# A graph layer on one core: node rows gathered during attention, a longer one-hot ring, and the expert weights placed in used rows

**Profiler page.** The page is one execution under the profiler, slowest core; times in us unless marked ns, Lnnn a source line. Parts: engine busy times, 40 slices in busy tenths (PEclk is TensorE's granted clock), DMA queues, the critical chain, the costliest instruction groups (busy, mean ns, idle before and its releaser), DMA issues.

```text
span 1557.7 us, 36917 instructions
## 1 busy us (share of the span) xinstructions
PE 1355.2 (87%) x9886; PEld 1200.4 (77%) x9886; DVE 1201.2 (77%) x4175; ACT 656.7 (42%) x1382; POOL 660.7 (42%) x841
## 2 busy tenths in 40 slices
PE   0679988998799568999999999999999999992995
PEld 0567777776678458999999998999998999991774
DVE  6979998995699656778877777877787877772774
ACT  0133334333344334444444444444444444441673
POOL 4779999986455571112111121121121111122676
PEclk9989999999899878999999999999999999995998
DMA  9930000001100120000000000000000000008561
GB/s 192 260 82 20 20 20 20 21 21 30 31 0 0 31 86 21 9 7 7 7 13 7 7 7 7 7 13 7 7 7 7 7 10 10 7 7 178 158 183 45
DMA packets 65973, 61.45 MB, mean 39 GB/s; under 512 B 22684, under 2 KB 60564, under 8 KB 65935
## 3 DMA queue, kind: packets, MB, share of 16 engines
q1 hardware_dynamic: 53199, 41.20, 11.1%
q0 software_dynamic: 12736, 19.80, 4.3%
HBM read 30.97 MB, written 34.04 MB: 42 GB/s over the span
## 4 chain that ended last, share of the span: by engine, by line
PE 56%; DVE 2%; issue 1%; DMA 1%; POOL 1%; ACT 0%; DVEq 0%; POOLq 0%; ACTq 0%
PE ps L850 20%; PE ps L851 19%; PE ps L840 9%; PE ps L972 3%; PE ps L981 2%; PE ps L962 2%; PE ps L870 1%; DVE x_sb L1167 1%; PE ps L860 1%; DMA tokens_in<-x_sb,slot_u 1%; POOL out L585 0%; DVE cr L1164 0%; DVE cm L1162 0%; PE ps L881 0%; DMA raw<-y_table,wix 0%
## 5 line engine op out<-in xcount | busy, mean ns | idle before, releaser
L850 PE MATMUL ps<-y_hi,cnt_T 128*126 128x258 f32 x2600 | 708.7, 305 | 46.9 <-DVE x_sb L1167 23.8
L851 PE MATMUL ps<-y_lo,cnt_T 128*126 128x256 f32 x2600 | 654.0, 283 | 0.0
L669 ACT CAST cnt_T<-ps 128x512 fp32r<-128x512 f32 x650 | 379.5, 588 | 436.1 <-PE ps L840 433.4
L850 PEld LDWEIGHTS ps<-y_hi,cnt_T 128*126 128x126 f32 x2600 | 495.0, 190 | 64.0 <-DVE x_sb L1167 31.5
L851 PEld LDWEIGHTS ps<-y_lo,cnt_T 128*126 128x126 f32 x2600 | 494.2, 190 | 0.0
L1153 DVE TENSOR_SCALAR oht<-iota_b,routed 128x128 bf16<-128x128 bf16 x1300 | 341.9, 263 | 99.1 <-PE ps L840 75.1
L1155 DVE TENSOR_SCALAR ohs<-iota_b,routed 128x256 bf16<-128x256 bf16 x1300 | 377.4, 291 | 0.2 <-issue 0.2
L840 PE MATMUL ps<-ohs,oht 128*128 128x256 bf16 x1300 | 253.9, 280 | 8.2 <-DVE ohs L1155 8.2
L743 PEld LDWEIGHTS ps<-vals,ohr 128*128 128x128 bf16 x832 | 82.5, 149 | 55.1 <-issue 42.9
L743 PE MATMUL ps<-vals,ohr 128*128 128x50 bf16 x832 | 92.0, 281 | 36.1 <-DVE ohr L1062 36.1
L560 POOL DMA_INDIRECT tokens_in<-x_sb,slot_u x50 | 63.5, 1271 | 125.6 <-DVE slot_u L1235 98.9
(11 more groups left out here) (195 smaller groups left out, 2198.2 us busy)
## 6 DMA issues: line engine op xcount, KB each, us to landing
tokens_in<-nobody SPq DMA_DIRECT2D x2, 5200.0 KB, 42.1
xs<-tokens_in SPq DMA_DIRECT2D x40, 260.0 KB, 2.8
y_table<-yz SPq DMA_DIRECT2D x50, 125.0 KB
x_sb<-in_x SPq DMA_DIRECT2D x1, 5600.0 KB
w_sb<-in_w SPq DMA_DIRECT2D x1, 2048.0 KB, 19.3
out<-ys,xs POOLq DMA_INDIRECT x80
raw<-y_table,wix POOLq DMA_INDIRECT x52, 2.8
tokens_in<-x_sb,slot_u POOLq DMA_INDIRECT x50, 4.0
```

Source lines behind the costliest of these rows:

```text
L669: act.copy(cnt_T[par][:].rearrange("p t h n -> p (t h n)"), ps[:, par, :]).then_inc(a_cn, 1)
L850: pe.matmul(ps[0:NB + 1, 2 + h, 0:D + 2], w, y_hi[:, g, :], start=(first and t == 0), stop=False)
L851: mm = pe.matmul(ps[0:NB + 1, 2 + h, 0:D], w, y_lo[:, g, :], start=False, stop=(last and t == 1))
```

**Timings so far.**

| What | us |
|---|---|
| median of 3 runs (lowest, highest) | 1561.23 (1559.27, 1562.95) |
| the profiled execution: time / span | 1560.0 / 1557.7 |
| TensorE busy / VectorE / ScalarE / GpSimd | 1355.2 / 1201.2 / 656.7 / 660.7 |
| first gather issued by GpSimd | 383.96 |
| first exponential of the attention loop done on ScalarE | 392.65 |
| first query addition (L445) begins on GpSimd | 400.43 |
| a step of the attention loop (start to start of VectorE's reciprocal, 482.99 to 487.61) | 4.62 |
| query addition on GpSimd (L445) in a step | 1.24 |
| issue of one gather (mean of L462), and the gap to the next | 1.02, 0.30 |
| last attention addition (L451) ends | 524.16 |
| first count matmul of the first block (L840) | 529.6 |
| first means added to `x_sb` (L1167), which ends the first block | 600.5 |
| in the first block, for a pair: VectorE's four one-hots, from 528.76 to the low parts at 529.49 | 0.73 |
| low part of one window on VectorE (median of L1145) | 0.416 |
| for a pair on ScalarE: two casts `y_hi`, one copy `cnt_T` | 0.71, 0.59 |
| TensorE busy from 680 to 720, of 40 us | 38.96 |
| the last block's means added | 1404.30 |
| first load of sorted tokens (`xs`) issued | 1431.96 |

**Task.**

```python
# x: 6250 nodes x 256, 106,250 edges (src, dst) sorted by dst; xn = layernorm(x)
agg  = segment_sum(xn[src'], dst')            # rows of the neighbours, summed by node
gnn  = xn @ W1.T + b1 + agg / max(cnt, 1) @ W2.T + b2
q, k = elu(xn @ Wq.T) + 1, elu(xn @ Wk.T) + 1 # 8 heads of 32
attn = (q @ (k.T @ v)) / max(q @ k_sum, 1e-6) # linear attention
x    = x + gnn + attn @ Wproj.T + bproj
xf   = layernorm(x)
idx  = argmax(xf @ router_w.T + router_b)     # one of 32 experts
x    = x + relu(relu(xf @ w1[idx] + b1[idx]) @ w2[idx] + b2[idx])
```

**Change tried.**

- All 52 windows are gathered inside the attention loop, two a step, behind that step's query addition, and straight into `y_raw`, which lies where the low parts will be: the low part of a window is later written over its raw rows. The buffers of the routing stage lie in the same memory, so the gathers begin once routing is over. With that the ring of 12 and its waits go.
- In the first block VectorE makes the low parts of the even windows and GpSimd those of the odd ones.
- The ring of one-hots has 8 + 2 buffers in place of 4 + 2.
- The columns of slots that the one-hots compare with are copied once a block into a fixed place (`cols`); before, each comparison addressed them through a register.
- The expert weights go into rows of `y_lo` that the last block has used. `w2`, with b2 as its last row and b1 as its last column joined on the host, is loaded from pair 17 of the last block on; `w1`, laid out on the host in the order of its place, at the end of that block. The separate loads of b1 and b2, the memset and the copy of b1 go.

```diff
-RING = 4
+RING = 8
...
-RAW = 12
+WL = 8
...
-        raw = sb("raw", [128, RAW, D])[:]
-        wix = sb("wix", [128, RAW // 4, 4], U32)[:]
+        cols = sb("cols", [128, 2, NG])
...
+        routing = ExitStack()
+
+        def rt(name, shape, dt=F32):
+            return routing.enter_context(nc.sbuf_tensor(name, shape, dt))[:]
+
+
+        blk, vs, vd, rank = (rt(n, [128, EC], BF16) for n in ("blk", "vs", "vd", "rank"))
...
+        hm0 = rt("hm0", [128, 128])
+        routing.close()
+        y_raw = routing.enter_context(nc.sbuf_tensor("y_raw", [128, NG, D], F32))[:]
+        routing.close()
+        y_lo = sb("y_lo", [128, NG, D], F32R)[:]
...
-        y_lo = pb("y_lo", [128, NG, D], F32R)
...
-        w1_sb = pb("w1_sb", [128, 2, NE, H])
-        w2_sb = pb("w2_sb", [H + 1, NE, D + 1])
-        b1_sb = pb("b1_sb", [H, NE])
+        flat = y_raw.rearrange("p g d -> p (g d)")
+        w2_sb = flat[0:H + 1, 0:NE * (D + 1)].rearrange("p (e d) -> p e d", d=D + 1)
+        w1_sb = flat[:, W1_AT * D:W1_AT * D + 2 * NE * H].rearrange("p (c e h) -> p c e h", c=2, h=H)
...
-            sp.wait_ge(x1_ready, 1)
-            for c in range(2):
-                sp.dma_start(w1_sb[:, c], w1[:, c * 128:(c + 1) * 128].rearrange("e p h -> p e h")).then_inc(s_ew, 16)
-            sp.dma_start(w2_sb[0:H, :, 0:D], w2.rearrange("e h d -> h e d")).then_inc(s_ew, 16)
-            sp.dma_start(w2_sb[H:H + 1, :, 0:D], b2.rearrange("e d -> () e d")).then_inc(s_ew, 16)
-            sp.dma_start(b1_sb[:], b1).then_inc(s_ew, 16)
+            fast = sp.value_load(fits[0:1, 0:1], min_val=0, max_val=1)
+            with sp.If(fast == 1):
+                sp.wait_ge(pe_d, (NI - 1) * QP + (W1_AT + 1) // 2)
+            with sp.If(fast == 0):
+                sp.wait_ge(x1_ready, 1)
+            sp.dma_start(w2_sb, w2).then_inc(s_ew, 16)
+            with sp.If(fast == 1):
+                sp.wait_ge(pe_d, NI * QP)
+            sp.dma_start(w1_sb, w1).then_inc(s_ew, 16)
...
-            def windows(r, place):
-
-                j = r * (RAW // 4) + place
-                wait(gp, w_in[place], r * 64)
-                gp.tensor_copy(wix[:, place, :], window_ix[:, bass.ds(j * 4, 4)]).then_inc(w_ix, 1)
-                gp.wait_ge(w_ix, j + 1)
-                for k in range(4):
-                    wait(gp, v_lo, j * 4 + (k + 1 - RAW))
-                    gp.sem_inc(alone_gp, 1)
-                    gp.indirect_dma_start(raw[:, place * 4 + k, :], None, y_table,
-                                          bass.IndirectOffsetOnAxis(ap=wix[:, place, k:k + 1], axis=0)).then_inc(w_in[place], 16)
+            def window(g):
+
+                gp.sem_inc(alone_gp, 1)
+                gp.indirect_dma_start(y_raw[:, g, :], None, y_table,
+                                      bass.IndirectOffsetOnAxis(ap=window_ix[:, g:g + 1], axis=0)).then_inc(w_in[g // WL], 16)
 
             gp.wait_ge(v_base, NS)
-            with gp.If(gp.value_load(fits[0:1, 0:1], min_val=0, max_val=1) == 1):
-                for place in range(RAW // 4):
-                    windows(0, place)
-            run(gp, G, [(0, q_add), (4, add_attention)], peel=6)
+            gp.wait_ge(v_m, 1)
+            gp.wait_ge(a_rv, NG)
+            fast = gp.value_load(fits[0:1, 0:1], min_val=0, max_val=1)
+            with gp.If(fast == 1):
+                for step in range(G + 4):
+                    if step < G:
+                        q_add(step, step % 2)
+                    for g in range(step * 2, min(step * 2 + 2, NG)):
+                        window(g)
+                    if step >= 4:
+                        add_attention(step - 4, step % 2)
+            with gp.If(fast == 0):
+                run(gp, G, [(0, q_add), (4, add_attention)], peel=6)
...
-                with gp.Fori(1, NG // RAW) as r:
-                    for place in range(RAW // 4):
-                        windows(r, place)
-                for place in range(NG % RAW // 4):
-                    windows(NG // RAW, place)
+                for q in range(QP):
+                    g = 2 * q + 1
+                    gp.wait_ge(a_hi, g + 1)
+                    gp.tensor_tensor(y_lo[:, g, :], y_raw[:, g, :], y_hi[:, g, 0:D].bitcast(F32), ALU.subtract).then_inc(p_lo, 1)
...
-                    gp.memset(w2_sb[H:H + 1, :, D:D + 1], 1.0).then_inc(p_w, 1)
                     gp.memset(hT[H:H + 1], 1.0).then_inc(p_w, 1)
-                    gp.wait_ge(p_w, 2)
+                    gp.wait_ge(p_w, 1)
                 root(g)
                 if g:
                     send(g - 1)
                 expert_ids(g)
                 slots(g)
             send(G - 1)
-            gp.wait_ge(p_w, 2)
-            gp.wait_ge(s_ew, 80)
-            gp.tensor_copy(w2_sb[0:H, :, D:D + 1].rearrange("p e a -> p (e a)"), b1_sb[:]).then_inc(p_w, 1)
...
-                    act.wait_ge(w_in[w % RAW // 4], 64 * (w // RAW + 1))
-                    act.copy(y_hi[:, w, 0:D], raw[:, w % RAW, :]).then_inc(a_hi, 1)
+                    if w % WL == 0:
+                        act.wait_ge(w_in[w // WL], 16 * min(WL, NG - w))
+                    act.copy(y_hi[:, w, 0:D], y_raw[:, w, :]).then_inc(a_hi, 1)
...
-            act.wait_ge(p_w, 3)
+            act.wait_ge(s_ew, 32)
+            act.wait_ge(x1_ready, 1)
...
-                        pe.wait_ge(v_lo, q * 2 + 2)
+                        pe.wait_ge(v_lo, q + 1)
+                        pe.wait_ge(p_lo, q + 1)
...
-                for t in range(2):
-                    v.wait_ge(a_hi, 2 * q + t + 1)
-                    v.tensor_tensor(y_lo[:, 2 * q + t, :], raw[:, (2 * q + t) % RAW, :], y_hi[:, 2 * q + t, 0:D].bitcast(F32),
-                                    ALU.subtract).then_inc(v_lo, 1)
-
-            def hot_slots(n, q, buf, i):
+                g = 2 * q
+                v.wait_ge(a_hi, g + 1)
+                v.tensor_tensor(y_lo[:, g, :], y_raw[:, g, :], y_hi[:, g, 0:D].bitcast(F32), ALU.subtract).then_inc(v_lo, 1)
+
+            def columns(i):
+
+                wait(v, v_o, i * QP)
+                v.tensor_copy(cols[:], routed[:, :, bass.ds(i, 1), :].rearrange("p k a g -> p k (a g)")).then_inc(v_cols, 1)
+                v.wait_ge(v_cols, i + 1)
+
+            def hot_slots(n, q, buf):
 
                 wait(v, pe_a, n - (RING - 1))
                 for t in range(2):
-                    c = i * NG + q * 2 + t
-                    v.tensor_scalar(oht[:, buf, t, :], iota_b[:, 0:128], routed[:, 0].rearrange("p i g -> p (i g)")[:, bass.ds(c, 1)],
-                                    None, ALU.is_equal)
-                    last = v.tensor_scalar(ohs[:, buf, t, :], iota_b[:], routed[:, 1].rearrange("p i g -> p (i g)")[:, bass.ds(c, 1)],
-                                           None, ALU.is_equal)
+                    c = q * 2 + t
+                    v.tensor_scalar(oht[:, buf, t, :], iota_b[:, 0:128], cols[:, 0, c:c + 1], None, ALU.is_equal)
+                    last = v.tensor_scalar(ohs[:, buf, t, :], iota_b[:], cols[:, 1, c:c + 1], None, ALU.is_equal)
                 last.then_inc(v_o, 1)
...
+                columns(0)
                 for q in range(QP):
-                    hot_slots(q, q, ring(q), 0)
+                    hot_slots(q, q, ring(q))
                     low(q)
 
                 def block_step(i, older):
 
+                    columns(i)
                     for q in range(QP):
-                        hot_slots(i * QP + q, q, ring(q), i)
+                        hot_slots(i * QP + q, q, ring(q))
...
-        "w1": a["L0_ffn_W1"], "b1": a["L0_ffn_b1"].T, "w2": a["L0_ffn_W2"], "b2": a["L0_ffn_b2"],
+        "w1": a["L0_ffn_W1"].reshape(NE, 2, 128, H).transpose(2, 1, 0, 3),
+        "w2": np.concatenate([np.concatenate([a["L0_ffn_W2"], a["L0_ffn_b2"][:, None]], 1),
+                              np.pad(a["L0_ffn_b1"], ((0, 0), (0, 1)))[:, :, None]], 2).transpose(1, 0, 2),
```

More of the change, by code:

```diff
@@ L25 @@
 NE, H = 32, 64
+W1_AT = -(-NE * (D + 1) // D)
 PG = 80
@@ L95, in ring, with gps_layer @@
     return q % RING if q < QP - TAIL else RING + q - (QP - TAIL)
-def gps_layer(nc, x, src, dst, wkv, wyz, wq, wproj, bias3, rw, rb, w1, b1, w2, b2, out):
+def gps_layer(nc, x, src, dst, wkv, wyz, wq, wproj, bias3, rw, rb, w1, w2, out):
     y_table = nc.dram_tensor("y_table", [N, D], F32).ap()
@@ L117, in gps_layer @@
         fits = sb("fits", [1, 1], I32)
-        raw = sb("raw", [128, RAW, D])[:]
-        wix = sb("wix", [128, RAW // 4, 4], U32)[:]
+        cols = sb("cols", [128, 2, NG])
[3 more added lines that the diff above has]
+        blk, vs, vd, rank = (rt(n, [128, EC], BF16) for n in ("blk", "vs", "vd", "rank"))
+        nobody = rt("nobody", [128, XR])
+        base_f = rt("base_f", [128, NG])
+        win_f = rt("win_f", [128, NG])
+        iota_i = rt("iota_i", [128, NW], BF16)
+        iota_r = rt("iota_r", [128, 128 * GC], BF16)
+        restart = rt("restart", [128, NW], BF16)
+        ident_b = rt("ident_b", [128, 128], BF16)
+        before = rt("before", [128, 128], BF16)
```

(33 more changed lines are left out.)

**Effect.** Run time went down by 2.6%.

The kernel after takes 1521.26 us (median of 4 runs, 1517.84 to 1522.56), beside 1562.09 us (median of 4, 1559.27 to 1564.68) for the kernel before on the same chip: a ratio of 0.9736, with a 95% interval from 0.9712 to 0.976. That is 40.8 us less. The forecast was 1532 us, 29 us less, within 1517 to 1546.

What follows compares the result with a forecast made beforehand. GpSimd was to limit the attention loop, TensorE, ScalarE and VectorE nearly level the first block, TensorE the later blocks. Loop +9, first block -32 and end -6 sum to -29 us: 1532 us, range 1517 to 1546.

Steps and rivals of the forecast that it cites:

- The first block: First of 25 aggregation blocks: from 71 us, waiting for gathers to land and the ring of 12, to some 39, -32 us.
- The slow start: Start of the first aggregation block: runs at half clock, counted within its some 39 us.
- The start of the attention loop: Ahead of the loop: first query addition starts at 392.65 instead of 400.43, no longer behind 12 gathers, -8 us.
- The step of the attention loop: Attention loop: two gathers make GpSimd the limit, a step takes some 5.3 us instead of 4.62, +17 us over 25.
- a loss of 9: Attention loop as a whole: -8 us at its start and +17 us in its steps, +9 us net.
- The blocks behind the first: Later aggregation blocks: keep 33.5 us each, TensorE busy 97%; longer ring and fixed columns help only VectorE, which has slack.
- The end: Expert stage: waits for weights and b1 copy until 1431.96; loaded earlier, starts some 3 us after last scatter's issue, -6 us.
- strongest way to no gain: Attention loop: gathers cost 2 us each and delay query additions, step about 6.8 us, +55 against -46, 1570 us; slower 0.03.

**Why the forecast of a gain was right, and too small by twelve microseconds.**

The forecast was 29 us less than before (1532 us); measured are 40.8 us less (1521.3 us).

**The cause of the gain.** The first aggregation block of the kernel before was paced by GpSimd, which had to issue 40 of the 52 gathers in it. That took 60.2 us, 1.51 each: 1.04 for the issue, 0.30 of gap between two, and 1.08 between two groups of four for a copy of their indices and the wait for it. The block took 70.9 us from its first count matmul to its means, the later blocks 33.5. With all windows gathered during the attention it takes 39.1 us. With the gathers put behind the attention again, straight into memory that holds all 52 windows and with no ring to wait for, it takes 73.1 us, and the kernel 1550.7 us instead of 1521.3. That kernel also makes all low parts on VectorE, which by itself changed nothing (1522.6 us). So 29.5 us hang on when the gathers are issued, with no ring of 12 buffers in either kernel. The ring was not free: its index copies took 9.7 us of GpSimd's time in the block and its waits for low parts 5.0. These some 15 us (an estimate from those rows) are hidden in the comparison, as the kernel without the ring issues 12 gathers more in the block, 15.6 us at 1.30. What the ring's removal alone would bring was not run.

**The first block, forecast -32 us: right in size (-31.0 us from the attention's end, -31.8 from the first count matmul), with another engine at its limit.** The forecast named as the waits of before the landing of gathers and the ring of 12. The landings were late because the issue was, and the waits for the ring were 5.0 us in all. For the time after, it had TensorE, ScalarE and VectorE nearly level at 1.15 to 1.3 us a pair. VectorE alone sets the block, at (563.43 - 527.16) / 26 = 1.40 us a pair, and is busy 39.0 of its 39.1 us. The slow start that the forecast counted on was there (granted clock 0.50 from 528 to 534 us, which is 1.2 GHz), but it was not what filled the block. So the 39 us came out right partly by luck. The 1.15 us taken for VectorE were too low: while GpSimd makes its low part, a one-hot takes 0.62 to 0.70 us instead of 0.24 to 0.28. With all low parts on VectorE the kernel took 1522.6 us and the block 38.7. So the sharing of that work, which looks like a quarter off VectorE's load, is worth nothing. The Trainium skill, GPSIMD Engine Reference, section Key points, says that GpSimd shares its SBUF interfaces with VectorE and contends with instructions in a 2-port performance mode or with two SBUF inputs. The stretched one-hots agree with that; VectorE's own low parts, with two inputs, stayed at 0.408 to 0.415 us in this trace. Where one of them began together with GpSimd's, it was GpSimd that paid: its low parts from 535.37 and 540.22, which began within 0.05 us of one on VectorE, took 0.96 and 0.88 us, while the others that the timeline lists singly took 0.63 to 0.72.

**The start of the attention loop, forecast -8 us: right.** The 12 gathers ahead of the loop held back the first query addition. From the copy ahead of the loop to the first reciprocal it took 18.0 us before and takes 9.3 now, -8.7 us.

**The step of the attention loop, forecast 5.3 us: the term that failed.** The mechanism was right: with two gathers in a step GpSimd becomes the limit, and, from the fifth step on, has no idle time left but for its gaps. The size was not. The forecast took 1.24 + 1.27 us of additions, 2 x 1.02 for the gathers and 0.3 to 0.4 of gap for each, and arrived at +17 us in 25 steps. Measured are 1.24 + 1.28 + 0.96 + 0.95 us, gaps of 0.16 and 0.30 us, and none behind an addition that follows a gather: 4.86 us, and 4.80 in the mean with the steps at the start, in which VectorE is still the slower one. From first to 25th reciprocal that is 115.3 us instead of 111.7, +3.6 us. In the kernel with no gathers in the loop the same 24 steps took 111.6 us, which shows that the gathers are what the 3.6 us pay for. With the start and an end longer by 1.3 us, the attention gained 3.8 us where a loss of 9 was forecast. These 13 us are the miss. The mean of 1.02 us held the 40 gathers of the first block (1.04 in the mean), while the 12 ahead of the loop took 0.94 to 0.97 after the first. The median of 0.966 and the gap of 0.30 between two of them were in the same trace, and so was the addition that began at 400.43 right behind the last of the 12, with no gap.

**The blocks behind the first, forecast no change: right.** Each takes 33.5 us in both traces, 24 of them 803.8 and 803.9 us. TensorE is busy 97% of the time from 640 to 680 us in both. The longer ring of one-hots brought nothing either (with the short one the kernel took 1519.7 us). The fixed columns were not undone alone; the blocks, which hold them, kept their 33.5 us.

**The end, forecast -6 us: right in size, and the wait was named wrongly.** The forecast had the expert stage wait for the weights and the copy of b1. These did end at that moment (1431.9), but the code lets the load of the sorted tokens wait for all scatters, not for the weights. It hung on the last scatter, which took 10.2 us to land, behind the weights' traffic, and takes 3.9 now. With the old transfers put back the kernel took 1527.8 us, and the scatter again 10.2 us. It needs both halves of the old way, or at least more than each half that was tried. With the new, contiguous weights loaded late the kernel took 1523.8 us (landing in 5.1 us), and with w1 alone in its old form 1521.1 us. With all the old transfers back, the engines that move data are full, at 189 to 232 GB/s, for 21 us (1374 to 1395), past the issue of the scatter at 1388.7, 17.4 us behind the last means; w1 alone in its old form is done some 4 us before that issue. What w2's old form does alone was not tried. The Trainium skill, DMA: Bandwidth & Descriptors, section Why small descriptors are slow (HBM only), says that a 256-byte descriptor pays a fixed overhead of about a quarter. The rates agree in direction: w1 in runs of 256 bytes moved at 214 to 218 GB/s with the engines fully busy, while the contiguous one, together with a scatter, reached 399 GB/s in a window of 3 us. That is more than a quarter apart, and what makes up the rest is open.

**What is left.** The stage from the load of sorted tokens to the end was 2.5 us shorter in the profiled execution. It can't be counted as a gain: in executions of kernels that have this stage unchanged (the kernel after, the one with the short ring of one-hots, the one with all low parts on VectorE) it took 123.3, 123.9 and 127.7 us. The forecast's strongest way to no gain, that a gather in the loop would cost 2 us with its gap, did not occur: two of them cost 2.37 us with their gaps.

**What to carry to other kernels.**

- When a stage needs many indirect gathers, price it by their issue on GpSimd (here 1.30 us each, 67.4 us for 52 in a row, and 1.51 each where an index copy stood between groups of four) and not by bytes or buffers. If the stage before has GpSimd partly idle, issue them there: 52 gathers cost the attention loop 3.6 us, and the first block became 31 us shorter.
- For an engine that is about to become a loop's limit, add up the durations and gaps of the closest rows (the median gather, the gap behind that kind of instruction). An allowance of 0.5 us a step became a miss of 13 us in 25 steps.
- When two variants of a stage take the same time, count what each does in it: 73.1 us with 52 gathers and 70.9 us with 40 is no proof that the difference between the variants is free.
- Handing part of VectorE's work to GpSimd has to be measured on VectorE's other instructions: here they lost about what was taken off (23 one-hots took 0.4 us more each, while 23 low parts of 0.41 us were made elsewhere).

**What was not expected of the hardware.**

- A one-hot on VectorE (one bf16 input of 128 or 256 columns) takes about 2.5 times as long, 0.62 to 0.70 us instead of 0.24 to 0.28, when it meets a two-input subtraction on GpSimd, and ends within 0.1 us of it (541.15 beside 541.10, 542.12 beside 542.04). VectorE's own two-input subtraction keeps its 0.41 us.
- An indirect gather of 128 rows of 1 KB took 0.94 to 1.35 us to issue in the busy attention loop and 0.94 to 1.23 behind it, with medians of 0.96 and 0.95, and 1.04 in the mean in the first block of before. Behind an addition the gap was 0.16 to 0.18 us, behind another gather 0.30.
- A small scatter issued behind 4 MB of weights in short runs, on another queue, lands 10.2 us after its issue instead of 3.9, though it is not ordered behind them by the program. Behind the same bytes in long runs, loaded at the same time, it landed in 5.1 us.
